# Final row loop reordered on VectorE, seven more rows of x kept, and constant products on TensorE in two waits

## The diff under test

`xt` gets 21 buffers in place of 14: seven more lie over tiles that are free by the last unit (stage, xg, kst), and their loads are issued at the start of that unit. VectorE's last loop is split into smaller pieces in another order: the first sum of the next row stands before the scale of this one, the second sum between the two output halves, the statistics last. TensorE runs products of constants, whose results nothing reads, at two places: 28 before the first unit's transposes, 128 after the last unit's products.

```diff
-NX = 14
+NX = 21
+        xt = ([stage[:, 2 * D * i:2 * D * (i + 1)].bitcast(F32) for i in range(4)]
+              + [xg[i][:, :].bitcast(F32) for i in range(2)] + [kst[:, :]] + xt)
...
                 if u == NU - 1:
+                    for h in range(2):
+                        y.wait_ge(stage_done[h], u)
+                    y.wait_ge(xtr_done, 2 * NU)
+                    y.wait_ge(kst_done, 16)
+                    for i in range(7):
+                        y.dma_start(xt[i], x_d[i * 128:(i + 1) * 128, :]).then_inc(xt_in[i], 16)
                     y.wait_ge(wq_out, 16 * 8)
                     y.wait_ge(p2_done, 32 * u + 4)
                     y.dma_start(wqT[:, :], wq_d).then_inc(wq_in, 16)
...
+            def spare(n, out):
+                for _ in range(n):
+                    pe.matmul(out[:, 0:256], identb[:, :], iota[:, :], start=True, stop=True)
...
             ins.then_inc(pick_done, 1)
+            spare(28, Y[3])
             pe.wait_ge(lnT_done, NSB)
...
             pe.wait_ge(gelu_done, 32 * NU)
+            spare(128, P[0])
             pe.wait_ge(yev_done, 4 * NU)
...
-            t_sum(0)
+            t_first(0)
+            t_second(0)
+            t_stats(0)
             for i in range(NSB + 2):
-                if i >= 2:
-                    t_out(i - 2, 0)
+                if i + 1 < NSB:
+                    t_first(i + 1)
                 if i < NSB:
                     t_scale(i)
                 if i >= 2:
+                    t_out(i - 2, 0)
+                if i + 1 < NSB:
+                    t_second(i + 1)
+                if i >= 2:
                     t_out(i - 2, 1)
                 if i + 1 < NSB:
-                    t_sum(i + 1)
+                    t_stats(i + 1)
```

More of the change, by code:

```diff
@@ L133, in build_program @@
         wqT = put("wqT", KD * D, BF16, 0)
-        xt = [put(f"xt{i}", D, F32, 16 + 4 * i) for i in range(NX)]
+        xt = [put(f"xt{i}", D, F32, 16 + 4 * (i - 7))[:, :] for i in range(7, NX)]
         ya = [put(f"ya{i}", D, F32, 72 + 4 * i) for i in range(NT)]
@@ L445, in sync_program @@
                     y.dma_start(wqT[:, :], wq_d).then_inc(wq_in, 16)
[L446 to L449, removed]
+                    for i in range(7, NX):
+                        if i % 4 == 3:
+                            y.wait_ge(p2_done, 32 * u + 4 * (1 + i // 4))
+                        y.dma_start(xt[i], x_d[i * 128:(i + 1) * 128, :]).then_inc(xt_in[i], 16)
                 for s in range(2):
@@ L457, in sync_program @@
                 if i + NX < NSB:
-                    y.dma_start(xt[i % NX][:, :], x_d[(i + NX) * 128:(i + NX + 1) * 128, :]
+                    y.dma_start(xt[i % NX], x_d[(i + NX) * 128:(i + NX + 1) * 128, :]
                                 ).then_inc(xt_in[i % NX], 16)
@@ L909, in quantise, with t_first, t_second, t_stats @@
                     v.engine_nop().then_inc(wqp_done, 1)
-            def t_sum(i):
-                k, r, m = i % NX, i % NT, i % 2
+            def t_first(i):
+                k, r = i % NX, i % NT
                 v.wait_ge(xt_in[k], 16 * (i // NX + 1))
                 v.wait_ge(ya_in[r], 16 * (i // NT + 1))
-                own.sig(v.scalar_tensor_tensor(xt[k][:, :], ya[r][:, :], wgt[0][:, i:i + 1], xt[k][:, :],
-                                               ALU.mult, ALU.add))
+                own.sig(v.scalar_tensor_tensor(xt[k], ya[r][:, :], wgt[0][:, i:i + 1], xt[k], ALU.mult, ALU.add))
+            def t_second(i):
+                k, r = i % NX, i % NT
+                v.wait_ge(yb_in[r], 16 * (i // NT + 1))
                 own.wait()
-                v.wait_ge(yb_in[r], 16 * (i // NT + 1))
-                own.sig(v.scalar_tensor_tensor(xt[k][:, :], yb[r][:, :], wgt[1][:, i:i + 1], xt[k][:, :],
-                                               ALU.mult, ALU.add))
+                own.sig(v.scalar_tensor_tensor(xt[k], yb[r][:, :], wgt[1][:, i:i + 1], xt[k], ALU.mult, ALU.add))
+            def t_stats(i):
+                k, m = i % NX, i % 2
                 own.wait()
@@ L1078, in scalar_program @@
                     s.wait_ge(ttr_done, i - 1)
-                s.activation(tln[i % 2][:, :], xt[i % NX][:, :], AF.Identity, bias=nmr[i % 2][:, 0:1],
+                s.activation(tln[i % 2][:, :], xt[i % NX], AF.Identity, bias=nmr[i % 2][:, 0:1],
                              scale=rstd[i % 2][:, 0:1]).then_inc(tln_done, 1)
```

## The program it belongs to

```python
# x: (8, 4096, 1024) f32
def moe(x):                                   # E=8, TOPK=2, D=1024, F=4096
    p = softmax(x @ gate_w); w, sel = top_k(p, 2); w = w / w.sum()
    h = gelu(einsum('td,edf->tef', x, w1) + b1)
    y = einsum('tef,efd->ted', h, w2) + b2
    return sum over the two experts of w * y
def ffn(x):
    wq = quantise_int4(kernel)                # one scale for all of it
    return x @ wq + bias + (x @ a) @ b
x = x + moe(layernorm(x))
x = x + ffn(layernorm(x))
```

## Where the time went without the edit

| What | Value |
|---|---|
| Median of three runs | 2618.49 us (2617.5 to 2619.21) |
| The profiled execution's own time | 2630.83 us |
| Its span, slowest core | 2629.3 us |
| Spans of the eight cores | 2603.5 to 2629.3 us |
| TensorE busy | 2454.7 us, 93% |
| VectorE busy | 566.4 us, 22% |
| ScalarE busy | 694.5 us, 26% |
| GpSimd busy | 822.6 us, 31% |
| Mean of DMA over the span | 124 GB/s |
| Chain that ended last: expert products L522 and L539 | 42% and 41% |
| Chain that ended last: final product L571 | 2% |

### Its profile

How to read it: one execution, slowest core, us unless ns; L and a number is a source line. 1 busy time by engine, 2 the same in 40 slices (tenths; PEclk the granted TensorE clock), 3 DMA queues, 4 the chain that set the end, 5 groups by cost and what they waited for, 6 DMA issues and landing times.

```text
span 2629.3 us, 44813 instructions; the slowest of 8 cores (2603.5 to 2629.3 us)
## 1 busy us (share of the span) xinstructions
PE 2454.7 (93%) x17369; PEld 1629.8 (62%) x17369; DVE 566.4 (22%) x1079; ACT 694.5 (26%) x1496; POOL 822.6 (31%) x804
## 2 busy tenths in 40 slices
PE   3359999999999999999999999999999999996887
PEld 2326666666666666666666666666666666663333
DVE  5561111111101111111101101101101101103887
ACT  6402222222222222222222222222222222222443
POOL 0013333333333333333333333333333333213330
PEclk9959999999999999999999999999999999998999
DMA  9957169239627822492385159113941111026993
GB/s 265 218 107 163 50 127 197 59 77 200 124 57 157 185 48 74 106 227 58 69 175 136 33 126 205 37 35 84 201 97 33 37 34 53 25 103 230 311 317 137
DMA packets 147025, 327.24 MB, mean 124 GB/s; under 512 B 82035, under 2 KB 82419, under 8 KB 130052
## 3 DMA queue, kind: packets, MB, share of 16 engines
q0 software_dynamic: 112928, 211.79, 39.0%
q1 hardware_dynamic: 33892, 112.59, 12.2%
HBM read 1428.30 MB, written 68.16 MB: 569 GB/s over the span
## 4 chain that ended last, share of the span: by engine, by line
PE 88%; DVE 5%; DMA 3%; issue 2%; ACT 1%; SPq 0%; DVEq 0%; POOL 0%; ACTq 0%; POOLq 0%
PE P L522 42%; PE Y L539 41%; DMA xbuf<-x 2%; PE Y L571 2%; PE T L503 1%; DVE stats L923 1%; DVE xt L919 1%; DVE xt L915 1%; ACT tln L1079 1%; PE Y L493 1%; DVE stats L650 0%; PE Y L575 0%; PE P L552 0%; SPq L402 0%; DVE stage L758 0%
## 5 line engine op out<-in xcount | busy, mean ns | idle before, releaser
L522 PE MATMUL P<-xT,W 128*128 128x256 bf16 x9984 | 1142.1, 273 | 0.9 <-DVE xT L856 0.9
L539 PE MATMUL Y<-W,hT 128*128 128x512 bf16 x4992 | 1128.2, 379 | 0.0
L522 PEld LDWEIGHTS P<-xT,W 128*128 128x128 bf16 x9984 | 973.8, 98 | 163.5 <-issue 1.2
L326 POOL DMA_INDIRECT W<-wcat,idx_w x532 | 553.4, 1040 | 1352.1 <-PE Y L539 737.1
L1051 ACT ACTIVATE hT<-P,b 128x256 bf16<-128x256 f32 x1248 | 523.0, 470 | 1669.2 <-PE P L522 1669.2
L539 PEld LDWEIGHTS Y<-W,hT 128*128 128x128 bf16 x4992 | 488.3, 98 | 522.8
L856 DVE COPY xT<-T 128x1024 bf16<-128x1024 bf16 x78 | 54.0, 692 | 1301.2 <-PE T L503 1301.2
L865 DVE TENSOR_TENSOR ysb<-Y,b 128x512 f32<-128x512 f32 x156 | 100.5, 685 | 455.5 <-PE Y L539 455.5
L875 DVE COPY W<-stage 128x4096 bf16<-128x4096 bf16 x76 | 92.8, 1222 | 172.6 <-PE Y L539 172.6
L571 PE MATMUL Y<-wqT,tlT 128*128 128x512 bf16 x512 | 124.3, 387 | 0.0
L309 POOL DMA_INDIRECT xg<-ln,idx_x x78 | 75.3, 965 | 79.8 <-issue 79.8
(11 more groups left out here) (145 smaller groups left out, 692.7 us busy)
## 6 DMA issues: line engine op xcount, KB each, us to landing
ys<-ysb SPq DMA_DIRECT2D x78, 512.0 KB, 2.9
xbuf<-x SPq DMA_DIRECT2D x32, 512.0 KB, 15.9
W<-wcat POOLq DMA_DIRECT2D x8, 2048.0 KB, 31.8
xt<-x SPq DMA_DIRECT2D x32, 512.0 KB, 8.6
W<-wcat,idx_w POOLq DMA_INDIRECT x532, 2.1
ln<-lnst SPq DMA_DIRECT2D x8, 1024.0 KB, 27.8
kst<-fk SPq DMA_DIRECT2D x16, 512.0 KB, 5.2
y<-ysb SPq DMA_DIRECT2D x16, 512.0 KB, 7.0
```

The source lines that it names most:

```text
L326: g.indirect_dma_start(W[c][:, half * 4096:(half + 1) * 4096], None, wcat_d, bass.IndirectOffsetOnAxis(ap=whalf(u, c, half), axis=0), boun ...
L522: ins = pe.matmul(P[q % 3][:, fl % 2 * BT:(fl % 2 + 1) * BT], W[c][:, k * CF + fl * 128:k * CF + (fl + 1) * 128], xT[u % 2][:, k * BT:(k + ...
L539: ins = pe.matmul(Y[2 * s + m][:, :], hT[n % 3][:, fj * BT + s * 128:fj * BT + (s + 1) * 128], W[c][:, 4096 + fj * D + m * 512:4096 + fj * ...
```

## Timing with the edit

The edit saved 0.7% of the run time.

The changed kernel is faster: the ratio of its time to that of the kernel before is 0.993, with a 95% interval of 0.9907 to 0.9953. On 2618.49 us that is about 18 us, which makes some 2600 us (2618.49 times 0.993). The others reach from 2589.7 to 2613.7 us.

What follows compares the result with a forecast made beforehand. A closed chain was taken to bound the final part at 6.41 us per row, VectorE after the change. 2618.5 less 15 (new order), 1.5 (clock, final part) and 2 (prologue) gave about 2600 us, range 2592 to 2610.

Steps and rivals of the forecast that it cites:

- a warm TensorE: Idle multiplications keep TensorE's clock up: 1 to 2 us saved in the final part, 2 us in the prologue.
- The pace of the loop: Final part: with sums moved into waits, VectorE sets 5.9 us per row against 6.41, gaining 15 us over 30 rows.
- The 5.6 us: VectorE's own work per row in the final part: sums, statistics, output halves and an estimated 0.3 us of small ones.
- The rival: Final part: DMA full, gathers late, order gains nothing, 128 products delay first transposes some 8 us: 2626 us; slower 0.03.

## Looking back

### Why the prediction came out, and which of its steps did not

The forecast was 2600 us, from 15 us in the final loop by the new order, 1 to 2 us there and 2 us in the prologue by a warm TensorE. The measured time, some 2600 us by the ratio 0.993, meets it, but in part by luck, for two of the steps were off in opposite directions: the loop brought 29.6 us on the median core in place of 15, and the constant products, which were to save 3 to 4 us, cost time.

**The main cause is the new order of VectorE's list in the final loop, as forecast.** With that order alone the kernel took 0.9917 of the time before (2592 to 2596 us); with everything else and the old order 1.0013. On the median core the loop of 32 rows fell from 204.5 to 174.9 us. The mechanism is the one forecast, the next row's sums put into VectorE's waits for ScalarE and TensorE: before, VectorE waited for ScalarE 10.2 to 11.8 us in the loop, and in the stretches after without waits for stores it waits for neither.

**The pace of the loop was mis-sized.** The forecast was that VectorE would set it at 5.9 us per row, 5.6 us of work and some gaps. In stretches without waits for stores it runs at 5.29 us, with VectorE and TensorE both full (24.14 and 25.00 of 25 us), so that no run tells which of the two sets it; over the whole loop a row takes 5.64 us (174.9 over 31 intervals). The 5.6 us were a sum of recorded durations; but in a list without waits each instruction starts some 0.07 us before its neighbour's recorded end, so the list is shorter than that sum. And waiting between dependent neighbours cost more than the marked idle time: from the first sum to the next start 1.45 us when that next one is the dependent second sum, 1.21 us when it is something else. The Trainium skill, "VectorE: DVE Perf Modes", section "The DRAIN you can't avoid", says of instructions chained with a semaphore after each that "the semaphore costs nothing extra here", and that an operation which is not held starts earlier; the trace agrees with the second, by those 0.07 us, and not with the first as a rule for dependent neighbours, which cost 0.24 us here.

**DMA at its limit was named as the way to no gain, and it took a part.** DMA moved some 300 to 340 GB/s at a busy share of some 0.95 to 1.0 in most of the loop before and after, so a faster loop asks for more than it has. The rival said that the gathers would come late, and it was doubted because VectorE did not wait for DMA; that held for the old pace alone. In the changed kernel it was the stores of y (VectorE waited 0.2 us for a gather, on one core): on the four cores whose stores the traces time, the median store was 6.7 to 10.0 us on its way before and 9.7 to 10.9 us after, the longest 9.1 to 12.5 us and 24.9 to 27.3 us, and VectorE waited 4.9 to 11.8 us for output buffers. With the fetches of x cut out of the loop those waits vanished and the loop took 166.2 us.

**The seven more rows of x were said to cost nothing and to relieve DMA later; right, and it was not put into the sum.** With the new order, and no constant products, the loop takes 183.3 us with 14 rows kept and 174.4 us with 21. With the old order the rows and the products together shortened the loop by 4.6 us, and the time not at all, as the first output came later on four cores.

**The constant products were forecast to save 3 to 4 us; they cost more than that.** Without them the kernel took 2582.7 to 2583.9 us, 0.9873 of the time before against 0.993 with them: some 15 us by the ratios, whose intervals just touch. In the final part they ran into gaps of mostly 1 to 2 us each on cores 0 to 3, 7.2 to 14.4 us in all, and held back the first transposes that stand behind them: the first output came 37 to 41 us after the last expert product, against 29 to 31 us before. On the slowest core a late ScalarE, some 5 us, was a part of it, but ScalarE was as late in the kernel before (up to 6.3 us on one core), so the products are not shown to cause that part. With 64 products of twice the width, so half the instructions for the same work, there were no gaps, but that is one execution on another chip. Where there were no gaps, TensorE stood idle for 3 us and more after the last product, and the transposes took 0.81 to 1.01 us against 1.01 without products; the first row's eight output products, which were to be shorter, took some 2.9 to 3.6 us in both kernels. The granted clock of core 1 shows both levels: 1.00 (2.4 GHz) while the products ran back to back and 0.50 (1.2 GHz) from 2390 to 2410 us, after they had thinned out. The Trainium skill, "TensorE: Matmul & The Clock Gate", Part 1, says that the throttled clock is the default and activity releases it; the trace agrees. Here products that ended before the work came bought next to nothing.

In the prologue the products did warm TensorE on most cores: the first unit's first eight transposes took 0.61 us on six of eight cores instead of 1.01. But two groups of eight, 0.4 us each, were all there was to save against the 2 us forecast, and the expert products began at 168.4 us on the median core with the products and at 167.9 us without: no gain that these runs show.

Why the products came through one by one stays open. One reading is that instructions came late. The Trainium skill, "Runtime: NRT & Kernel Launch", section "Instruction fetch mechanics", has each engine's instructions fetched in blocks by DMA and calls the cost of it mostly hidden. The trace does not bear this reading out: while the products trickled, no packet of the instruction queues that the trace names moved on those four cores, though the gathers kept DMA at a share of 0.93 and more on core 1.

### What to carry to other kernels

In a loop where an engine works through its list in order, put independent work between an instruction and the one that needs its result, and work out the new pace from starts in a stretch without waits, not from a sum of durations. Then ask what the faster loop demands of DMA: rows loaded ahead of it were worth 9 us of the loop here, because stores shared DMA with them. Filling a wait with idle products needs a look at what stands behind them in the list; here it was best to leave them out.

### What the runs showed of the hardware that was not expected

- Products with nothing to wait for trickled, one in up to 2.3 us, after 108 to 120 of them, on all four cores of one die and on none of the other, while DMA was loaded and no packet of an instruction queue moved. In the run with products half as wide no product was late, but ScalarE was, on the other die.
- ScalarE was late in the first rows of the final part without any added product, by up to 6.3 us on two cores of the kernel before, for a reason that the profile does not name.
- VectorE's records overlap by some 0.07 us in a list without waits; a dependent neighbour starts 0.17 us behind the end.
- In the loop DMA stayed at some 300 to 340 GB/s before and after; more demand showed as longer flights of stores (the longest of a core from 9.1 to 12.5 us before to 24.9 to 27.3 us after), not as more bytes.
